# Attention and a routed expert layer on one core: maxima one tile ahead of the exponentials, router in four parts, expert weights split inside attention, Tanh and fp32 down products in the shared pieces

## The diff under test

Stage A keeps its steps but their content shifts. DVE makes the maxima of tile p+1 in step p, after the sum with x, the statistics and the variance; ACT begins a step with both halves of the exponentials of tile p, then takes the router's exponential, zTh, and only then q of tile p+2 and z of p-1 (one step earlier each). PE begins with the scores of p+1 and ends with `attend` of p, in the same step as its exponentials. The router of a batch is in four parts (scores, best and indices, picks, rows), one per step. The x tiles are loaded in five groups (1, 1, 2, 4 and 8 tiles).

Expert weights have places of their own: raw values are loaded into the memory of the low parts (two experts per load, behind the context loads of tiles 4 to 7), DVE rounds one expert per step in steps 3 to 9, and POOL subtracts in place. The eighth expert is rounded by ACT and subtracted by DVE in expert slots 2 to 4. DVE also rounds the shared up weights in steps 0 and 1 (ACT did). The shared down weights and the hidden product stay fp32, and a down tile is three fp32 matmuls; s_hh and s_hl go. Pieces 0 to 2 are done by all engines in steps 16 to 18. In early pieces ACT computes Tanh of half the argument, and DVE completes the Silu in two instructions; late pieces keep Silu. The padding rows are written to memory after the loads of tile 8, and the eight padding copies no longer stand between weight loads.

```diff
+        FIRST_SPLIT, LAST = DC + 1, E - 1
+        LATE_SPLIT = 2
+        def splitting(p):
+            e = p - FIRST_SPLIT
+            return e if 0 <= e < LAST else None
...
+            def expert_weights(i):
+                es = slice(2 * i, 2 * i + 2)
+                sp.dma_start(up_raw[:, es, :], up_wT[:, es, :]).then_inc(ew_in[i], 16)
+                sp.dma_start(dn_raw[:, es, :], down_wT[:, es, :]).then_inc(ew_in[i], 16)
...
+            load_x(3)
+            sp.dma_start(su_raw[:, :, :], shared_upT).then_inc(sw_in, 16)
             for p in range(NL, NT):
-                load(p)
+                load_rows(p)
+                load_columns(p)
+                if p < NL + E // 2:
+                    expert_weights(p - NL)
+                if p == NL:
+                    load_x(4)
...
-            sp.wait_ge(out_done, NT)
-            for n in range(NP):
-                before = n - 2 if n % 2 else n - 4
-                if before >= 0:
-                    sp.wait_ge(ew_low, before + 1)
-                sp.dma_start(stage(n), pieces[n][2]).then_inc(staged(n)[0], 16)
-                if n == NP // 2:
-                    pad_experts()
+            pad_experts()
...
+            def expert_low(e):
+                pool.wait_ge(ew_high, 2 * e + 1)
+                nc.gpsimd.tensor_tensor(upl[:, e, :], up_raw[:, e, :], uph[:, e, :].bitcast(F32),
+                                        ALU.subtract).then_inc(ew_low, 1)
+                pool.wait_ge(ew_high, 2 * e + 2)
+                nc.gpsimd.tensor_tensor(dnl[:, e, :], dn_raw[:, e, :], dnh[:, e, :].bitcast(F32),
+                                        ALU.subtract).then_inc(ew_low, 1)
...
-                    act.wait_ge(shm_done, n)
-                    copy(s_hh[0:m, g % 2, c, :], s_hm[0:m, (n - 1) % 2, :]).then_inc(shh_done, 1)
-            def expert_high(n):
-                act.wait_ge(*staged(n))
-                copy(pieces[n][0], stage(n)).then_inc(ew_high, 1)
+                    if n in EARLY:
+                        nc.scalar.activation(s_sg[0:m, n % 2, :], s_gu[n % 3][0:m, 0:GN], ACT.Tanh,
+                                             scale=0.5).then_inc(ssg_done, 1)
+                    else:
+                        nc.scalar.activation(s_sg[0:m, n % 2, :], s_gu[n % 3][0:m, 0:GN], ACT.Silu).then_inc(ssg_done, 1)
...
+            def split_high(e):
+                copy(uph[:, e, :], up_raw[:, e, :]).then_inc(hi_late, 1)
+                copy(dnh[:, e, :], dn_raw[:, e, :]).then_inc(hi_late, 1)
...
             for p in STEPS:
-                if live(p - 3):
-                    k = p - 3
-                    act.wait_ge(zt_done, k + 1)
-                    copy(zTh[:, :, k * P:(k + 1) * P], zT.rearrange("p (c t) -> p c t", c=DC)).then_inc(zh_done, 1)
                 if live(p):
                     exponentials(p, 0)
-                if live(p + 1) or live(p - 2):
-                    normalised(p)
-                if live(p):
                     exponentials(p, 1)
-                if 0 <= p < DC + 1:
-                    shared_high(p)
                 if live(p - 3):
                     act.wait_ge(lg_done, p - 2)
                     nc.scalar.activation(el[:, p - 3, :], logits, ACT.Exp, scale=-1.0).then_inc(el_done, 1)
-            for n in EARLY:
+                if live(p - 2):
+                    k = p - 2
+                    act.wait_ge(zt_done, k + 1)
+                    copy(zTh[:, :, k * P:(k + 1) * P], zT.rearrange("p (c t) -> p c t", c=DC)).then_inc(zh_done, 1)
+                if live(p + 2) or live(p - 1):
+                    normalised(p)
+                if ahead(p) is not None:
+                    shared_piece(ahead(p))
+            for n in range(len(AHEAD), PAUSE):
                 shared_piece(n)
-                if n < NP:
...
+                    if n in EARLY:
+                        link(nc.vector.scalar_tensor_tensor(s_sg[0:m, n % 2, :], s_sg[0:m, n % 2, :], 1.0, u, ALU.add, ALU.mult))
+                        nc.vector.scalar_tensor_tensor(h, s_sg[0:m, n % 2, :], 0.5, g,
+                                                       ALU.mult, ALU.mult).then_inc(shm_done, 1)
+                    else:
+                        nc.vector.tensor_tensor(h, s_sg[0:m, n % 2, :], u, ALU.mult).then_inc(shm_done, 1)
...
+            def expert_high(e):
+                dve.wait_ge(ew_in[e // 2], 32)
+                nc.vector.tensor_copy(uph[:, e, :], up_raw[:, e, :]).then_inc(ew_high, 1)
+                nc.vector.tensor_copy(dnh[:, e, :], dn_raw[:, e, :]).then_inc(ew_high, 1)
...
             for p in STEPS:
-                if live(p):
-                    maxima(p, 0)
-                if live(p - 2) or live(p + 1):
-                    minus_means(p - 1)
-                if live(p):
-                    maxima(p, 1)
                 if live(p - 1):
                     add_attention(p - 1)
                 n_mv = statistics(p)
+                if n_mv:
+                    plus_eps(p, n_mv)
+                if live(p + 1):
+                    maxima(p + 1, 0)
                 if live(p):
                     inverse_sums(p)
                 if n_mv:
-                    plus_eps(p, n_mv)
+                    minus_means(p)
+                if live(p + 1):
+                    maxima(p + 1, 1)
+                if 0 <= p < DC:
+                    shared_high(p)
+                if splitting(p) is not None:
+                    expert_high(splitting(p))
                 if p == 1:
                     dve.wait_ge(const_done, 8)
-                r = batch(p, LAG_A)
+                if ahead(p) is not None:
+                    shared_piece(ahead(p))
+                r = batch(p, LAG_SCORE)
                 if r is not None:
-                    n_top[r] = route_a(r)
-                r = batch(p, LAG_B)
+                    n_score[r] = route_scores(r)
+                r = batch(p, LAG_TOP)
                 if r is not None:
-                    route_b(r, n_top[r])
+                    n_top[r] = route_top(r, n_score[r])
+                r = batch(p, LAG_PICK)
+                if r is not None:
+                    route_pick(r, n_top[r])
                 r = batch(p, LAG_ROW)
...
-                three(s_dn[t % 2], [(s_hh[0:m, g % 2, c, s], s_hl[0:m, g % 2, c, s], sdh[0:m, c, :], sdl[0:m, c, :])
-                                    for c, m in enumerate(CHUNK)]).then_inc(sdn_done, 1)
+                for c, m in enumerate(CHUNK):
+                    last = mm(s_dn[t % 2], s_hm[0:m, g % 2, c, s], sd[0:m, c, :], start=(c == 0), stop=(c == SC - 1))
+                last.then_inc(sdn_done, 1)
...
             for p in STEPS:
-                if live(p - 1):
-                    attend(p - 1)
                 if live(p + 1):
                     scores(p + 1)
-                if live(p):
-                    keep_warm(FILL)
                 if p == 3:
                     pe.wait_ge(const_done, 8)
                 r = batch(p, LAG_ROW)
                 if r is not None:
                     ranks(r)
+                if live(p):
+                    keep_warm(FILL)
                 if live(p - 3):
                     route_logits(p - 3)
+                if live(p - 2):
+                    z_T(p - 2)
+                if ahead(p) is not None:
+                    shared_piece(ahead(p))
                 if live(p):
                     keep_warm(FILL_Z)
-                if live(p - 2):
-                    z_T(p - 2)
-                if p in AHEAD:
-                    shared_piece(AHEAD.index(p))
-            for r in range(PLACED, NT // RB):
-                ranks(r)
+                    attend(p)
             for n in range(len(AHEAD), PAUSE):
                 shared_piece(n)
+                if n == len(AHEAD):
+                    for r in range(PLACED, NT // RB):
+                        ranks(r)
```

More of the change, by code:

```diff
@@ L43, in sb, with shared_place @@
             return stack.enter_context(nc.sbuf_tensor(name, shape, dt))
+        def shared_place(name, shape):
+            with nc.sbuf_tensor(name + "_raw", shape, F32) as raw:
+                pass
+            return sb(name, shape, F32R), raw
         def sem(name):
@@ L253, in tails_after, with ahead @@
             return range(min(TAILS * i, NT - GT), min(TAILS * (i + 1), NT - GT)) if i >= 0 else range(0)
[L256 to L270 removed]
+        FIRST_SPLIT, LAST = DC + 1, E - 1
[3 more added lines that the diff above has]
+            return e if 0 <= e < LAST else None
+        def ahead(p):
+            return p - NT if p in AHEAD else None
         ESTEPS = range(SLOTS + 3)
@@ L980, in shared_down @@
                 t = GT * g + i
-                pe.wait_ge(shl_done, SC * (g + 1))
+                pe.wait_ge(shm_done, SC * (g + 1))
+                if t == 0:
+                    pe.wait_ge(sd_in, 16)
                 if t >= 2:
```

238 lines of the change are left out of this document (106 added, 132 removed).

## The computation

```python
x = x + attn(layernorm(x), ctx, ctx)      # scaled = einsum('bsd,bse->bde', q, k) / 16, softmax over d
                                          # out = einsum('bde,bse->bsd', attn, v): 256 x 256 per sequence
x = x + ffn(layernorm(x))
# ffn: shared = (silu(g) * y) @ shared_dw.T, with y, g = split(xf @ shared_gw.T), 352 wide
#      scores = sigmoid(xf @ gate_w.T); the 2 best of 8 by scores + bias, weights scores / their sum
#      each chosen expert: (silu(g_e) * u_e) @ down_w[e].T, 176 wide, times its weight
```

## Where the time went without the edit

| | us |
|---|---|
| three runs: median (lowest to highest) | 286.57 (285.07 to 289.64) |
| the profiled execution | 285.05 |
| its span | 283.1 |
| PE busy, PEld busy | 229.8, 206.7 |
| DVE busy, ACT busy, POOL busy | 165.8, 142.6, 113.9 |
| mean granted clock of PE | 0.917 |

### One profiled run, no edit

One profiled execution on the slowest core, in us unless ns is written; L12 is line 12 of the kernel. 1 busy time (PEld: TensorE's weight loads), 2 busy tenths in 40 slices (PEclk: granted clock), 3 DMA queues, 4 the chain that ended last, 5 costly groups with the idle time before them and its releaser, 6 DMA issues.

```text
span 283.1 us, 5933 instructions
## 1 busy us (share of the span) xinstructions
PE 229.8 (81%) x1684; PEld 206.7 (73%) x1684; DVE 165.8 (59%) x558; ACT 142.6 (50%) x433; POOL 113.9 (40%) x151
## 2 busy tenths in 40 slices
PE   7678878887888795398847599999999999999350
PEld 7556656655665595298837499999999999899350
DVE  2557666776766637957145655665656656246850
ACT  2386576567556426425035356555655665434540
POOL 5234611314565677770000014544444445504651
PEclk9799999999999959779966889999999999999855
DMA  5997232133211362554453224434443442254991
GB/s 172 247 265 196 61 109 60 56 92 95 83 41 39 96 223 99 187 188 128 121 174 99 88 86 129 137 125 127 133 135 119 137 135 96 76 167 135 273 298 37
DMA packets 27582, 37.28 MB, mean 132 GB/s; under 512 B 5696, under 2 KB 20800, under 8 KB 27424
## 3 DMA queue, kind: packets, MB, share of 16 engines
q1 hardware_dynamic: 24144, 27.33, 33.1%
q0 software_dynamic: 3408, 9.57, 9.3%
HBM read 23.14 MB, written 14.87 MB: 134 GB/s over the span
## 4 chain that ended last, share of the span: by engine, by line
PE 53%; DVE 12%; DMA 9%; SPq 8%; ACT 8%; issue 5%; POOL 2%; POOLq 0%; ACTq 0%; DVEq 0%
PE bank L895 12%; PE bank L896 12%; PE bank L897 12%; PE bank L999 5%; ACT att L527 4%; DMA att<-expert_out 4%; PE bank L910 4%; PE bank L1039 3%; PE bank L1055 3%; DMA x_all<-x 3%; DMA att<-down_wT 2%; SPq L313 2%; ACT q L540 2%; SPq L324 2%; SPq L322 1%
## 5 line engine op out<-in xcount | busy, mean ns | idle before, releaser
L477 POOL DMA_INDIRECT expert_out<-att,yi x39 | 37.4, 959 | 83.8 <-ACT att L490 83.5
L429 POOL DMA_INDIRECT slot_rows<-z_all,desti x32 | 33.5, 1048 | 8.9 <-issue 8.6
L999 PE MATMUL bank<-ident 128*128 128x128 f32 x212 | 34.7, 310 | 1.7 <-POOL ident L371 1.7
L895 PE MATMUL bank<-zTh,suh 128*128 128x256 f32 (+1 forms) x96 | 29.9, 311 | 6.8 <-DVE crT L769 6.4
L999 PEld LDWEIGHTS bank<-ident 128*128 128x128 f32 x212 | 29.2, 212 | 7.3 <-issue 5.7
L441 POOL TENSOR_TENSOR rstd<-ve,mhalf 128x2 f32<-128x2 f32 (+1 forms) x19 | 12.5, 655 | 49.5 <-DVE ve L640 49.5
L527 ACT ACTIVATE att<-bank,nb 128x256 f32<-128x256 f32 x64 | 29.6, 471 | 4.8 <-DVE nb L660 4.6
L910 PE MATMUL bank<-q,cr 64*128 64x256 f32 x128 | 19.1, 419 | 14.6 <-ACT q L540 14.6
L895 PE MATMUL bank<-uph,xh 128*128 x78 | 29.1, 373 | 0.8 <-DVE xl L853 0.8
L896 PE MATMUL bank<-zTl,suh 128*128 128x256 f32 (+1 forms) x96 | 29.1, 303 | 0.0
L897 PE MATMUL bank<-zTh,sul 128*128 128x256 f32 (+1 forms) x96 | 29.0, 302 | 0.0
(11 more groups left out here) (130 smaller groups left out, 638.6 us busy)
## 6 DMA issues: line engine op xcount, KB each, us to landing
cr<-slot_rows SPq DMA_DIRECT2D x39, 136.0 KB, 2.1
att<-expert_out SPq DMA_DIRECT2D x16, 256.0 KB, 3.7
att<-up_wT SPq DMA_DIRECT2D x8, 352.0 KB, 3.9
x_all<-x SPq DMA_DIRECT2D x16, 128.0 KB, 2.5
cr<-ctx_kv SPq DMA_DIRECT2D x16, 128.0 KB, 2.5
crT<-ctx_kvT SPq DMA_DIRECT2D x16, 128.0 KB, 2.2
att<-down_wT SPq DMA_DIRECT2D x8, 256.0 KB, 3.5
out<-x_all SPq DMA_DIRECT2D x16, 128.0 KB, 3.6
```

Source lines behind the costliest of these rows:

```text
L429: nc.gpsimd.indirect_dma_start(slot_rows, bass.IndirectOffsetOnAxis(ap=desti[:, k, t:t + 1], axis=0), z_all[:, t, :], None).then_inc(sent, 16)
L477: nc.gpsimd.indirect_dma_start(expert_out, bass.IndirectOffsetOnAxis(ap=yi[:, t:t + 1], axis=0), ys[t % 3], None).then_inc(y_out[t % 3], 16)
L895: mm(o, ah, bh, start=(n == 0), stop=False)
L999: mm(warm, ident[:], ident[:], start=first and i == 0, stop=False, skip_group_check=True)
```

## Measured

Faster: a run takes 4.9% less time than it did.

The changed kernel takes 272.56 us (median of 4 runs, 271.76 to 273.57), the kernel before 287.6 beside it (285.07 to 289.64): a ratio of 0.951 (95% interval 0.942 to 0.959). The forecast was 270, from 259 to 280. The profiled execution took 271.76, its span 270.0.

The account below looks back on a forecast made before the run. The stage between attention and expert slots was taken as held by weight staging, not arithmetic. Attention 93.6, that stage 49, expert slots 88.2 and end 37.6 sum to 268.4; with 1.95 outside the span 270 us, range 259 to 280.

Parts of the forecast that it names:

- B: Last routing and shared expert pieces, from the last attention product to the expert slots: 49 us forecast (44 to 56), before 63.31.
- Staging and expert splits leave B: Between attention and expert slots: ACT and DVE need no weight DMA there any more; PE is late next.
- The alternating part: Steps 16 to 18 to the last rank product, PE alternating with DVE: 18.4 us, plus 4.2 for lost clock after attention.
- The dense part: After the last rank product: 12 up pieces at 1.33 and eight down tiles at 1.3, together 26.4 us at full clock.
- Plain steps of 4.8: Attention steps 10 to 14, without splits: 4.8 us each (4.6 to 5.43), PE's own work being 4.6.
- S(4) at 25, steps 3 to 5 at 5.6: Attention: score product of tile 4 at 25 us, then three steps of 5.6 us on the DVE and POOL loop.
- In steps 6 to 9 ... 6.2: Attention: four router parts on DVE just after the rounding, 0.7 to 0.9 us each, make these steps 6.2 us each.
- POOL holds DVE: Rival, chance 0.13: router parts in steps 6 to 9 wait for both POOL subtractions; four steps of 7.4 us, total 276.
- The splits hide: Rival, chance 0.20: POOL's 2.9 us fit in, steps 3 to 9 fall to the loads' floor, attention 88, total 261.
- 253 GB/s: SP's queue rate in attention: 12.5 MB to the padding, so the ninth context tile lands at 50 to 52 us.
- PE's clock falls in attention: Rival, chance 0.03: idle PE drops to 1.2 GHz in steps 3 to 14, 4.6 us become 9.2, total 314.
- C, 2.2 us for table and split: Expert slots: table load of 1.28 us at the first Silu and ACT's half-hidden late split, 86.0 + 2.2 = 88.2 us.

Follow-up runs that it names:

- e9_pads_last: The kernel before with SP issuing the eight padding copies behind the last weight load instead of in the middle of the loads: 290.47 us, 1.013 of the kernel before.
- e5_late: The changed kernel with the seven early splits moved behind attention, ACT rounding, DVE subtracting three experts and POOL four after its scatters: 273.67 us.
- e3_warm: The changed kernel with six warming products ahead of the rank products and logits in steps 16 to 18 and ahead of the last rank products: 271.5 us.
- e7_best: The changed kernel with early splits behind attention on ACT and DVE only, warming products, zeroing behind the slot table, PE's shared-piece wait at the second slot: 259.55 us.
- e11_two_parts: The changed kernel with the router's scores and top picks in one step again, three parts instead of four: 278.33 us, 0.976 of the kernel before.
- e1_route_first: The changed kernel with DVE doing the router's part before it rounds the expert's weights in each step: 273.90 us.
- e4_max_back: The changed kernel with the maxima of tile p made in step p again, not one step ahead: 307.53 us, 1.070 of the kernel before.
- e8_silu: The changed kernel with Silu and one product in the early shared pieces instead of Tanh and the two-step product: 270.93 us.

## Afterwards

### Why the prediction was right, and where its steps were off

The verdict (faster, 270) stands, and so does the reason (B was held by staging), with an open end told in the first term. The stages, forecast against trace: A 93.6 and 95.5, B 49 and 51.7, C 88.2 and 85.4, D 37.6 and 37.5. The errors partly cancel (A 1.9 and B 2.7 us longer than forecast, C 2.8 shorter), so that the total came this close is in part luck; these are the terms.

- *"Staging and expert splits leave B".* Right as to what it does: no wait for weights is left and the table is in time. That the splits had to leave for it is not shown: by e9_pads_last the padding copies alone, out of the way of weights and slots, might have given most of B's 11.65 us.
- *The alternating part, 18.4 and 4.2 for the clock.* The sum, 22.6, came out at 21.9; the shares did not. At 0.82, 0.91 and 1.00 of the clock (e5_late, e3_warm, e7_best) the part lasts 19.5, 19.8 and 19.2, at 0.61 and 0.62 it lasts 21.9 to 22.6, so the clock is worth 2 to 3.4 us, not 4.2, and DVE's chain a little more than 18.4. The prediction shows no terms for the 18.4, so which of them was short stays open.
- *The dense part, 26.4.* Measured 29.8. A down tile was right (1.1 to 1.3 against 1.3). Two terms failed: a matmul of an up piece takes 0.12 us by the starts above (118.72 to 118.84), not 0.111, which over 144 of them is 1.3 (it was so before, too, nine in 1.07 us: two of the 36 in the earlier trace rows began ahead of the four microseconds); and the 2.1 us of PE's wait for the end of the last piece were not in the sum at all.
- *Plain steps of 4.8.* Right: 4.5 to 4.9, in steps 10 to 13 here and in all of e5_late.
- *S(4) at 25, steps 3 to 5 at 5.6.* S(4) came at 23.05 (at 23.2 to 25.3 in e11_two_parts, e1_route_first and e5_late), the first of the three steps took 4.5 us and the other two 5.70 and 5.63, so the loop is right where the trace has it alone. S(7) was thereby 2.9 us early, which paid for most of the next term.
- *"In steps 6 to 9 ... 6.2".* This term failed. Four steps, from the score products of tile 7 at 38.86 to those of tile 11 at 68.07, took 29.2 us instead of 24.8. The router stood beside POOL's subtractions and was held, and PE, which waited 2.2 us for the held picks, then went at its lower clock (eight records of warming products, which take 1.09 us at the full one):

```profile
61.30 0.19 PE L981 MATMUL bank<-both,below 128*128 128x8 bf16 x1 [2.22 <-DVE both L712]
...
61.77 2.04 PE L1028 MATMUL bank<-ident 128*128 128x128 f32 x8
```

This was the rival "POOL holds DVE" at the place it named; by e1_route_first, where `ve` is held instead of the router, the change of place is worth 2.6 us. I had given the hold 6.3 over all seven steps; no run takes away the hold alone. By e5_late the splits as a whole cost A 10.7 us.
- *"The splits hide"* fell with the same run.
- *Loads.* The term "253 GB/s" was too low: the page shows 315 to 394 GB/s from the third to the sixth slice of the span, nothing waited, and S(9) came late (52.70) only because the steps did: in e5_late, with the same loads, it is at 47.94.
- *"PE's clock falls in attention".* Not as a state of all steps (0.95 granted), but the mechanism is real: in e4_max_back, where PE idles in every step, A's clock is 0.84.
- *C, 2.2 us for table and split.* Failed: next to nothing of either shows in PE's waits. ACT's timeline at the first slots, to set beside the earlier trace rows:

```profile
148.24 1.28 ACT L584 ACT_TABLE_LOAD   x1
...
150.02 0.79 ACT L505 ACTIVATE uph<-upl_raw 128x704 fp32r<-128x704 f32 x1
```

PE's one wait there is the 0.8 us for the low part of the rows, as long as the one in the kernel before, and C is no longer (85.37 us at a clock of 1.00, 85.99 at 0.98 before). The Trainium skill ("ScalarE: Activation LUTs", section "What ACT_TABLE_LOAD costs") puts a switch at 2.66 us with the drain; by that my term would have been larger still. The load itself agrees (1.28), but neither here nor in e8_silu does one show on PE's path.

My prediction did not price the parts apart, and there the runs surprise most. Undone alone, the maxima cost 35 us, scores and best in one step 6, Tanh nothing; and the splits inside attention are 9 us worse than the same splits behind it on ACT and DVE (272.56 against 263.43).

### What to carry to other kernels

When a wait for data is removed, ask for each engine that takes over the work what loop it already stands in: the splits went from a stage in which ACT and DVE mostly waited into one whose loop runs over DVE and POOL, and beside the shared pieces there was room for them once nothing had to be fetched. Do not let long POOL tensor operations run back to back beside DVE instructions that other engines wait for, however small these are. When something stands in a queue in front of what an engine waits for, look for what stands behind it as well: e9_pads_last only moved the wait. Undo the parts of a compound change one at a time: here one of them, taken back, turned the gain into a loss, and one could have been left out.

### What was not expected of the hardware

The hold of DVE need not end with one POOL instruction. In e5_late DVE's sum got no turn between eight POOL subtractions in a row and lasted 12.08 us instead of 0.18. It can end there: in the changed kernel the scalar addition ended at 46.38, when the first of two such subtractions ended (46.34) and the second had begun (46.30). What decides is not shown. The Trainium skill ("SBUF — State Buffer", section "Who interferes with whom") has the exclusion, for the whole of an instruction; that a waiting DVE instruction can be passed over again and again is this trace's to say. Nor does it take two SBUF inputs: the scalar addition (1.65 instead of 0.17 us, one input of 128 by 32) and the conversion to row numbers (0.88 instead of 0.21) were held as well, while a reduction (0.22) and statistics (0.41) went on beside the same subtractions. The same section has conversions and scalar operations among those that can contend; this trace agrees.
